# Local attention: PV products on eight 64x32 array tiles in place of four of 64x64

## The diff under test

The inner loop over two halves of 64 output columns (one head of each parity) becomes one over four quarters of 32: `quarter // 2` picks the head and `at` the 32 columns of its values. Each matmul loads 64x32 values, streams the same 32 columns of probabilities, and writes 32 partitions of the same bank. A half of a block is 128 matmuls on eight tiles of 64x32 instead of 64 on four of 64x64. Banks, semaphores and the order of everything else are unchanged.

```diff
                     for w in range(4):
-                        for half in range(2):
+                        for quarter in range(4):
                             for p in range(PARITIES):
-                                c = 2 * k + half
+                                c, at = 2 * k + quarter // 2, quarter % 2 * 32
                                 rows = slice(64 * p, 64 * p + 64)
                                 last[p] = nc.tensor.matmul(
-                                    banks[p][64 * half:64 * half + 64, k * P + WIN * w:k * P + WIN * w + WIN],
-                                    values(t, w, p)[:, c * EL:(c + 1) * EL], pT[rows, c, WIN * w:WIN * w + WIN],
+                                    banks[p][32 * quarter:32 * quarter + 32, k * P + WIN * w:k * P + WIN * w + WIN],
+                                    values(t, w, p)[:, c * EL + at:c * EL + at + 32], pT[rows, c, WIN * w:WIN * w + WIN],
                                     start=True, stop=True, skip_group_check=True)
```

## What the kernel has to compute

```python
DEPTH, HEADS, DIM_HEAD, WINDOW = 6, 16, 64, 32

def local_attention(q, k, v):
    ...
    bk2, bv2 = (look(bk), look(bv))          # each window of 32 with the one before it: 64 keys
    ...
    sim = jnp.einsum('bhwie,bhwje->bhwij', bq, bk2) * QK_SCALE
    sim = jnp.where(mask, -jnp.finfo(sim.dtype).max, sim)
    attn = jax.nn.softmax(sim, -1)
    out = jnp.einsum('bhwij,bhwje->bhwie', attn, bv2)
    return out.reshape(b, h, n, d)

for i in range(DEPTH):
    x = attn_layer(shift_tokens(x), Wqkv[i], q_scale[i], k_scale[i], Wo[i]) + x
    x = ffn_layer(shift_tokens(x), ln_g[i], ln_b[i], W1[i], b1[i], W2[i], b2[i]) + x
```

## Baseline

| what | value |
|---|---|
| time, median of 3 runs | 4568.3 us (4567.04 to 4571.56) |
| profiled execution: span from first to last instruction | 4564.8 us |
| TensorE matmul (PE) busy | 4319.8 us (95%), 68,794 instructions |
| TensorE weight load (PEld) busy | 2569.1 us (56%), 68,794 instructions |
| VectorE (DVE) busy | 3279.7 us (72%) |
| ScalarE (ACT) busy | 2761.6 us (60%) |
| GpSimd (POOL) busy | 2196.0 us (48%) |
| granted TensorE clock, mean | 0.986 |

### One profiled run, no edit

One profiled execution on the slowest core, in us unless ns is written; L12 is line 12 of the kernel. 1 busy time (PEld: TensorE's weight loads), 2 busy tenths in 40 slices (PEclk: granted clock), 3 DMA queues, 4 the chain that ended last, 5 costly groups with the idle time before them and its releaser, 6 DMA issues. The chain is left out here.

```text
span 4564.8 us, 172744 instructions
## 1 busy us (share of the span) xinstructions
PE 4319.8 (95%) x68794; PEld 2569.1 (56%) x68794; DVE 3279.7 (72%) x5779; ACT 2761.6 (60%) x5481; POOL 2196.0 (48%) x1997
## 2 busy tenths in 40 slices
PE   7999999998699999999999999999999999999995
PEld 4555555555455555655555655655555555556553
DVE  4666666665577777877787777777777777777772
ACT  4544555554466666666666666666666666666663
POOL 0000000000466766766666666666666666676661
PEclk9999999999899999999999999999999999999996
DMA  1000000000121112211121112211121111221112
GB/s 39 8 8 6 8 8 4 8 6 3 48 53 49 48 49 63 52 49 50 42 72 50 47 47 61 58 48 44 49 63 52 49 49 46 65 53 49 48 44 65
DMA packets 145061, 189.72 MB, mean 42 GB/s; under 512 B 34151, under 2 KB 66298, under 8 KB 144250
## 3 DMA queue, kind: packets, MB, share of 16 engines
q1 hardware_dynamic: 144250, 178.39, 14.4%
HBM read 29.39 MB, written 4.19 MB: 7 GB/s over the span
## 5 line engine op out<-in xcount | busy, mean ns | idle before, releaser
L1368 POOL TENSOR_TENSOR cs<-cs 128x512 f32<-128x512 f32 x768 | 978.1, 1277 | 527.5 <-DVE cs L1691 523.4
L1492 PE MATMUL psum<-wqkv,xw 128*128 128x512 f32 x2304 | 1191.8, 609 | 34.6 <-DVE tiled L1632 26.3
L1691 DVE TENSOR_TENSOR cs<-psum,rots 128x1024 f32<-128x1024 f32 x768 | 933.9, 1221 | 230.1 <-PE psum L1492 223.5
L1377 POOL TENSOR_TENSOR qk<-cs,rn 128x512 f32<-128x512 f32 x768 | 777.2, 1044 | 330.2 <-ACT rn L1559 305.9
L1575 ACT ACTIVATE sq<-psum 128x512 f32<-128x512 f32 x768 | 459.0, 598 | 611.9 <-DVE cs L1691 577.2
L1403 POOL MEMSET qTl<- 128x2048 f32 x1 | 1.8, 1805 | 1171.2 <-POOLq L516 1171.2
L1645 DVE TENSOR_REDUCE ss<-sq 128x8 f32<-128x512 f32 x768 | 520.0, 677 | 7.0
L1439 PEld LDWEIGHTS psum<-pT,vw 64*64 64x64 f32 x18624 | 401.2, 135 | 182.3 <-issue 181.8
L1497 PEld LDWEIGHTS psum<-ident,qk 128*128 128x128 f32 x3088 | 356.9, 142 | 226.4 <-issue 164.2
L1492 PEld LDWEIGHTS psum<-wqkv,xw 128*128 128x128 f32 x2304 | 368.7, 190 | 199.0 <-issue 172.9
L1497 PE MATMUL psum<-ident,qk 128*128 128x128 f32 x3088 | 444.9, 278 | 21.4 <-POOL qk L1377 16.1
(11 more groups left out here) (207 smaller groups left out, 6762.3 us busy)
## 6 DMA issues: line engine op xcount, KB each, us to landing
vw<-vl SPq DMA_DIRECT2D x768, 128.0 KB, 2.4
vw<-vl SPq DMA_DIRECT2D x672, 64.0 KB, 2.0
wqkv<-in_wqkv SPq DMA_DIRECT2D x42, 256.0 KB, 3.7
wol<-in_wol SPq DMA_DIRECT2D x7, 512.0 KB, 4.0
w1l<-in_w1l SPq DMA_DIRECT2D x7, 341.0 KB
xin<-in_x SPq DMA_DIRECT2D x9, 256.0 KB, 2.8
xr<-in_x SPq DMA_DIRECT2D x8, 256.0 KB, 3.0
sums<-sumout SPq DMA_DIRECT2D x8, 256.0 KB, 2.3
```

Of the source, the lines that this page charges most:

```text
L1368: summed_rot.done(nc.gpsimd.tensor_tensor(own, own, halves(cs[:, t % 2, j, 1, :])[:, :, ::-1, :], ALU.add), at)
L1377: rotated.done(nc.gpsimd.tensor_tensor(qk[:, j, :].rearrange("p (h c) -> p h c", c=EL), cs[:, t % 2, j, 0, :].rearrange("p (h c) -> p h c" ...
L1492: last = nc.tensor.matmul(ps[:, :], xw[:, t * P:(t + 1) * P], wqkv[:, col:col + BANK], start=True, stop=True)
L1691: parts.done(V.tensor_tensor(cs[:, t % 2, j, :, :].rearrange("p i (h c) -> p i h c", c=EL), twice, by_head, ALU.mult), at)
```

## Timing with the edit

Run time went up by 10.2%.

The changed kernel takes 5034.1 us (median of 4; 5024.1 to 5039.1) against 4569.5 us: the ratio is 1.1016, 95% interval 1.1001 to 1.1032, or 465 us slower. The profiled execution spans 5022.3 us, 457.5 us more than the one before.

The account below looks back on a forecast made before the run. TensorE was taken to bound the kernel: 388 PV halves at 0.45 us more each add 175 us to the 4569.5 us before, less a few us of swallowed waits, for 4740 us (8 chances in 10 for 4670 to 4800 us).

Parts of the forecast that it names:

- the direction: The whole kernel: slower, at a chance of 0.87; within 0.2% 0.04, faster 0.09.
- TensorE sets the time where the change acts: Steady part of the transformer stage: TensorE busy 974 of 1000 us at full clock, every other engine below 79%.
- What a PV half costs in TensorE's stream goes almost whole into the time, less a few us that swallow waits: PV halves: 0.45 us added to each of 388 passes into the time, less a few us where TensorE idles today.
- A pair costs 12.3 ns, a cost of the pair and not of its columns, so a half takes 1.52 us and the change adds 175 us: PV halves: 128 pairs at the scores' 12.3 ns take about 1.52 us against 1.07 us, 175 us over 388 halves.
- The 0.06 us for entry and exit: Each PV half: an estimated 0.06 us, paid once in a half, taken off the 1.58 us of 128 pairs.
- The strongest way to the other side: 7 ns a pair, 4522 us: PV halves: 32 columns make pairs about 7 ns, a half 0.95 us, the kernel about 4522 us; chance of faster 0.09.

## Review

### Why the prediction was wrong

The prediction had the direction, and gave 4740 us (4670 to 4800) where 5034 us was measured. The main cause of the measured outcome is one that it did not have: the supply of TensorE's instructions. The change doubles the pairs of weight load and matmul in the PV products (probabilities times values), which come in 388 pieces, each for half of a block of 128 tokens. Such a half is now 256 TensorE instructions in 1.25 us where nothing stops it, and an instruction fetch, which brings 256 of them, took 2.5 us in the median from its start to their use. TensorE runs dry, 210 times before a PV matmul. The idle time in the transformer stage rose from 90 to 399 us, 309 of the 457.5 us that the trace became longer.

- *TensorE sets the time where the change acts.* This held: it was busy 974 of 1000 us there, and what it lost the kernel lost, to the microsecond of the span.
- *What a PV half costs in TensorE's stream goes almost whole into the time, less a few us that swallow waits.* This is the step that failed. It priced the array's work and put the wait for instructions at nothing, without a reason. Before the change that was nearly so: TensorE was idle 7 us before PV matmuls with no releaser, and in the steady part 256 of its instructions never started in under 2.8 us; after the change the shortest such time was 1.1 us, and that idle time 241 us. The idle time was in the trace before, too, at the same kind of spot and with the same label, "issue", but small. With eight tiles and 64 columns streamed in half as many pairs the kernel took 4496.9 us and the idle time before PV matmuls was 27 us; with the old four tiles and small matmuls added to make 128 pairs a half it took 5089.2 us and the idle time was 123 us. So the stops go with the density of instructions and not with the tile's shape.
- *A pair costs 12.3 ns, a cost of the pair and not of its columns, so a half takes 1.52 us and the change adds 175 us.* Mis-sized: a half that nothing stops takes 1.25 us, 9.8 ns a pair, so 388 x 0.18 = 70 us. (The 0.06 us for entry and exit were an estimate; no run shows them by themselves.) The PV stream grew by 103 us all the same, but most of the rest, some 35 us, is the last matmul before each stop, which runs out its 0.195 us alone; the lower clock adds only about 6 us (13.1 ns a pair at half clock, 10.5 ns at full). Columns do count: over whole traces 10.6 ns a pair with 32 columns, 12.8 ns with 64, 13.8 ns with 80 in the mean.
- *The strongest way to the other side: 7 ns a pair, 4522 us.* It asked the right question of the stream. Its 7 ns, put for pairs with half the scores' columns, were an estimate that no run shows: 9.8 ns a pair was measured, and the 1.25 us a half lies about midway between its 0.95 us and the forecast's 1.52 us. That it would have lost even so, as faster pairs run dry sooner, is argued and not shown. What was tried is the other way: with the PV matmuls streaming more columns, 160 us of added array work cost 26 us.
- *A term that was not there:* TensorE's other lines took 45 us more. The granted clock was at half for 203 us, against 72. Between 1300 and 4400 us the trace before has no stretch at half clock; the trace after has 23, each of which began within a stop of TensorE of over 1.3 us or at most 1.4 us behind its end. Over five traces the projections' stream goes with the time at half clock (1059.6 us at 72, 1073.6 at 114, 1077.0 at 138, 1087.9 at 203, 1107.7 at 267). That the stops cause the lower clock is argued from this order, not tried alone.

### What to carry to other kernels

Count the instructions of a change, not only its columns: before splitting a matmul into smaller ones, see how long 256 TensorE instructions last in the densest stretch, and set that beside the 2.5 us of a fetch here. At 2.8 us (the kernel before) the idle time before PV matmuls was 7 us, at 2.3 us (eight tiles with half as many pairs) 27 us, and in the five traces with 1.5 us or less 123 us and more; no run places the limit more closely. Idle time of TensorE that "issue" ends, in stops of about a microsecond that lie multiples of 256 instructions apart and end just after a packet of the instruction queue, points to a want of instructions. Fewer, longer matmuls cured it here. The remedy must act in the dense stretch itself: with nearly all score products left out, which takes out about as many instructions as the change adds, the idle time before PV matmuls stayed at 252 us.

### What the runs showed of the hardware

- TensorE's instructions came in packets of 16 KB (12.55 MB in 766), 256 instructions each (194 more packets for 49,664 more instructions). After the change a packet took 0.88 to 2.6 us, median 1.05 us, and the first matmul that waited for one ran 1.4 us after its landing (median). The packets were hardly slower than before (median 0.98 us); there were more of them in the dense stretches. The queue took 1.1% of the DMA engines' time, against 0.8% before, while TensorE's idle time rose by 309 us: the share of a queue did not tell of the waits for it.
- A pair on eight tiles of 64x32 with 32 columns went through in 9.8 ns where no stop came, against 16.7 ns on four tiles of 64x64 before: 1.7 times the rate of pairs, for half the work in each.
